# Row maxima in pairs of heads, at two places of a step, and PSUM banks by longest disuse

### What is the reference?

```python
qk = jnp.where(causal, jnp.einsum('bthd,bshd->bhts', qh, kh), -jnp.inf)   # first branch; the second is alike
attn = jax.nn.softmax(qk, axis=-1)
qkv = jnp.einsum('bsdh,bhts->bthd', vh, attn)
...
top1 = jnp.argmax(logits, axis=-1).reshape(-1)                            # second branch: experts
act = u1 * jax.nn.sigmoid(u2)
...
return x + s * silu(f)
```

### Which lines change?

The kinds of units, their number, their matmuls and their reductions stay. What differs:

- `spread_maxima` places pairs (heads 0 and 2, or 1 and 3, of one item), so a step has 0, 1 or 2 pairs. Over the 214 steps that have any, 140 have one and 74 have two; before, 30 steps had four units, 87 three, 96 two and 3 one.
- `maxima_at` returns the first pair, issued between `scores(n, 0)` and `scores(n, 1)`, and the rest, issued after `values` and `turn`. Nothing stands between `scores(n, 1)` and `values` any more.
- `max_pair` issues both halves of every kind; it waits for both banks before its first matmul. Each unit's semaphore is raised by the last matmul of its own half; before, a paired kind raised both at its end.
- `half` is gone: rows 0 to 63 always come first.
- `turn` and all works up to step 286 take the longest unused of the banks 4, 5 and 7, in place of bank 7.
- `project_first` waits for the last use of its bank.
- On VectorE the first pair's reductions come before `copy_out` and `normalise`, the second pair's behind them.

```diff
-UNIT_HALF, UNIT_PAIR = (0, 1, 0, 1), (0, 0, 1, 1)
+UNIT_PAIR = (0, 0, 1, 1)
...
             while u < UNITS and (n == end - 1 or done * total < own * work):
-                for _ in range(2 if paired(u // HG) else 1):
-                    out[n].append((a, u // HG, u % HG))
-                    done += item_width(u // HG) + GAP
-                    u += 1
+                out[n].append((a, u // HG, u % HG))
+                done += 2 * (item_width(u // HG) + GAP)
+                u += 2
...
 def maxima_at(n):
     u = MAXIMA[n] if n < N else []
...
-    x = cut((len(u) + 2) // 3)
-    y = cut(max(x, (len(u) + 2) // 3 + (len(u) + 1) // 3))
-    return u[:x], u[x:y], u[y:]
+    return u[:1], u[1:]
...
     def oldest():
+        if n >= TAIL:
+            return 7
         return min((4, 5, 7), key=lambda bank: max(i for i, use in enumerate(out) if use[1] == bank))
...
-            out.append((("turn", ended(n - LAG - 1)), 7, "D"))
+            out.append((("turn", ended(n - LAG - 1)), oldest(), "D"))
...
-            elif (name, k) in [w for ws in FRONT_AT.values() for w in ws]:
-                out.append(((name, k), (4, 5, 7)[free % 3], "A" if name in ("X", "AV") else "D"))
-                free += 1
             else:
-                out.append(((name, k), 7, "A" if name in ("O", "G", "H", "E", "L") else "D"))
+                out.append(((name, k), oldest(), "A" if name in ("X", "AV", "O", "G", "H", "E", "L") else "D"))
...
+                banks = [PS[:, BANK["unit", u + e], :] for e in range(2)]
                 for e in range(2):
                     free(("unit", u + e))
...
+                pieces = PIECES_OF.get(kind, ((kind, 0, BPC),))
+                for q0, k0, n in pieces:
+                    for e in range(2):
+                        rows = slice(64 * e, 64 * e + STACK)
                         for r in range(0, P, STRIP):
                             q = q0 * P + r
-                            last[e] = pe.matmul(PS[r:r + STRIP, BANK["unit", u + e], col0:col0 + n * P],
...
+                            last = pe.matmul(banks[e][r:r + STRIP, col0:col0 + n * P], QA[rows, b, c, pr, q:q + STRIP],
+                                             KA[rows, b, kc, pr, k0 * P:(k0 + n) * P],
+                                             start=not diagonal, stop=not diagonal or q0 == BPC - 1)
+                        if q0 == pieces[-1][0]:
+                            last.then_inc(s_mm, 1)
...
-                for e in (1 - half[0], half[0]):
+                for e in range(2):
...
-                parts = maxima_at(n)
-                for p in range(2):
-                    if n < N:
-                        scores(n, p)
-                    for unit in parts[p]:
-                        max_unit(unit)
+                first, later = maxima_at(n)
+                if n < N:
+                    scores(n, 0)
+                for unit in first:
+                    max_pair(unit)
+                if n < N:
+                    scores(n, 1)
                 if 0 <= n - LAG < N:
                     values(n - LAG)
                 if ended(n - LAG - 1) is not None:
                     turn(ended(n - LAG - 1))
-                for unit in parts[2]:
-                    max_unit(unit)
+                for unit in later:
+                    max_pair(unit)
```

More of the change, by code:

```diff
@@ L272, in bank_uses @@
             out.append((("values", 0), 6, None))
-        parts = maxima_at(n)
-        for u in (*parts[0], *parts[1]):
-            out.append((("unit", unit_number(u)), oldest(), "M"))
+        first, later = maxima_at(n)
+        for u in first:
+            for e in range(2):
+                out.append((("unit", unit_number(u) + e), oldest(), "M"))
         if ended(n - LAG - 1) is not None:
-            out.append((("turn", ended(n - LAG - 1)), 7, "D"))
-        for u in parts[2]:
-            out.append((("unit", unit_number(u)), oldest(), "M"))
+            out.append((("turn", ended(n - LAG - 1)), oldest(), "D"))
+        for u in later:
+            for e in range(2):
+                out.append((("unit", unit_number(u) + e), oldest(), "M"))
         for name, k in works(n):
@@ L298, with last_use @@
 READ = {r: {key: i for i, key in enumerate([k for k, b, x in USES if x == r])} for r in ("A", "D")}
+def last_use(bank):
+    return [key for key, b, reader in USES if b == bank][-1]
 def before_use():
@@ L1010, in turn_k, with max_pair @@
                              RK, ID).then_inc(s_fl, 1)
-            half = [1]
-            def max_unit(unit):
+            def max_pair(unit):
                 a, item, hh = unit
                 c, kind, kc = ITEMS[item]
-                b = SLOT_OF[a] % NBUF
+                b, u, pr = SLOT_OF[a] % NBUF, unit_number(unit), UNIT_PAIR[hh]
+                diagonal = kind == "diagonal"
                 if hh == 0 and item == FIRST_ITEM[c]:
                     loaded(SLOT_OF[a], c)
[L1020 to L1040, removed]
+                banks = [PS[:, BANK["unit", u + e], :] for e in range(2)]
                 for e in range(2):
@@ L1044, in max_pair @@
                     pe.wait_ge(s_cm, 1)
-                    for e in order:
+                    for e in range(2):
                         for r in range(0, P, STRIP):
-                            pe.matmul(PS[r:r + STRIP, BANK["unit", u + e], :].rearrange("p (j s) -> p j s", s=P),
+                            pe.matmul(banks[e][r:r + STRIP, :].rearrange("p (j s) -> p j s", s=P),
                                       MASK[64 * e:64 * e + 64, M_EYE:M_EYE + STRIP],
@@ L1050, in max_pair @@
                                       .broadcast_to([64, BPC, P]), start=True, stop=False)
[L1051 to L1054 removed]
+                col0 = 0
+                pieces = PIECES_OF.get(kind, ((kind, 0, BPC),))
+                for q0, k0, n in pieces:
+                    for e in range(2):
+                        rows = slice(64 * e, 64 * e + STACK)
                         for r in range(0, P, STRIP):
                             q = q0 * P + r
[L1057 to L1060 removed]
+                            last = pe.matmul(banks[e][r:r + STRIP, col0:col0 + n * P], QA[rows, b, c, pr, q:q + STRIP],
[3 more added lines that the diff above has]
+                            last.then_inc(s_mm, 1)
                     col0 += n * P
[L1062 to L1064 removed]
             def loaded(slot, c):
@@ L1644, in _ @@
             for n in range(END):
-                parts = maxima_at(n)
-                for unit in (*parts[0], *parts[1]):
-                    max_unit(unit)
+                first, later = maxima_at(n)
+                for unit in first:
+                    max_pair(unit)
                 if ended(n - LAG) is not None:
```

41 lines of the change are left out of this document (13 added, 28 removed).

### What does the profiler show before the change?

How to read it: one execution, slowest core, us unless ns; L and a number is a source line. 1 busy time by engine, 2 the same in 40 slices (tenths; PEclk the granted TensorE clock), 3 DMA queues, 4 the chain that set the end, 5 groups by cost and what they waited for, 6 DMA issues and landing times.

```text
span 759.6 us, 31292 instructions
## 1 busy us (share of the span) xinstructions
PE 652.9 (86%) x13575; PEld 221.9 (29%) x13575; DVE 530.0 (70%) x1174; ACT 572.6 (75%) x682; POOL 185.0 (24%) x358
## 2 busy tenths in 40 slices
PE   2287888989999999999889999988887899899993
PEld 1132222222223322321322222233222222355542
DVE  6886442788887667777678888867877788355426
ACT  1166878779887898889787988866776797888881
POOL 5272304101031103110311032010221255135340
PEclk9989989999999999999999999999999999999996
DMA  4112224204112000100120002000000052345522
GB/s 132 47 57 61 64 82 144 69 4 94 48 49 65 10 3 26 48 11 2 38 65 4 3 19 64 22 3 3 3 4 2 3 187 77 82 142 156 162 86 71
DMA packets 36580, 41.99 MB, mean 55 GB/s; under 512 B 6508, under 2 KB 26988, under 8 KB 36444
## 3 DMA queue, kind: packets, MB, share of 16 engines
q1 hardware_dynamic: 34772, 36.81, 16.5%
q0 software_dynamic: 1248, 2.57, 1.0%
q10 hardware_dynamic: 424, 0.62, 0.3%
HBM read 29.41 MB, written 10.24 MB: 52 GB/s over the span
## 4 chain that ended last, share of the span: by engine, by line
PE 50%; DVE 14%; ACT 14%; issue 11%; SPq 7%; DMA 3%; POOL 0%; POOLq 0%; ACTq 0%; DVEq 0%
PE PS L1114 20%; ACT PR L957 13%; PE PS L1092 12%; PE PS L983 6%; PE PS L1030 5%; DVE MP L1437 4%; DVE MP L1434 3%; PE PS L1057 3%; SPq L564 3%; SPq L565 3%; PE PS L1047 1%; PE PS L1124 1%; DMA k_shared<-WORKQ 1%; SPq L567 1%; DMA k_parts<-WORKK 1%
## 5 line engine op out<-in xcount | busy, mean ns | idle before, releaser
L957 ACT ACTIVATE PR<-PS 128x1024 f32<-128x1024 f32 (+1 forms) x576 | 525.3, 978 | 85.3 <-PE PS L1092 81.5
L1114 PE MATMUL PS<-PR,VA 128*18 128x512 f32 (+3 forms) x2560 | 294.0, 541 | 2.5 <-DVE OT L1458 1.3
L1437 DVE TENSOR_REDUCE MP<-PS 128x1 f32<-128x512 f32 x384 | 246.9, 685 | 57.6 <-PE PS L1030 54.9
L1092 PE MATMUL PS<-QA,KA 58*32 58x512 bf16 (+3 forms) x5120 | 233.4, 355 | 28.1 <-ACT PR L957 20.5
L767 POOL TENSOR_SCALAR_AFFINE_SELECT PR<-PR 128x256 f32<-128x256 f32 x256 | 102.1, 418 | 419.1 <-ACT PR L957 415.5
L1434 DVE TENSOR_REDUCE MP<-PS 128x4 f32<-128x512 f32 (+2 forms) x192 | 106.5, 599 | 47.2 <-PE PS L1057 46.8
L1030 PE MATMUL PS<-KA,QA 56*32 56x512 f16 x1536 | 131.9, 380 | 0.8 <-DVE MP L1437 0.4
L1092 PEld LDWEIGHTS PS<-QA,KA 58*32 58x32 f16 x5120 | 66.3, 90 | 198.5 <-ACT PR L957 174.5
L1114 PEld LDWEIGHTS PS<-PR,VA 128*18 128x18 f32 x2560 | 46.9, 97 | 106.8 <-issue 97.8
L1030 PEld LDWEIGHTS PS<-KA,QA 56*32 56x32 bf16 x1536 | 34.7, 89 | 68.0 <-DVE MP L1437 44.5
L1057 PE MATMUL PS<-KA,QA 56*32 56x128 f16 (+1 forms) x2048 | 38.3, 230 | 8.7 <-DVE MP L1434 8.2
(11 more groups left out here) (183 smaller groups left out, 409.2 us busy)
## 6 DMA issues: line engine op xcount, KB each, us to landing
WORKQ<-in_W SPq DMA_DIRECT2D x16, 450.0 KB, 3.4
QA<-q_parts SPq DMA_DIRECT2D x124, 48.0 KB
WORKK<-in_W SPq DMA_DIRECT2D x7, 450.0 KB, 4.1
KA<-k_parts SPq DMA_DIRECT2D x64, 48.0 KB
q_parts<-WORKQ SPq DMA_DIRECT2D x4, 384.0 KB, 2.7
q_parts<-WORKK SPq DMA_DIRECT2D x4, 384.0 KB, 3.8
expert_tokens<-ZERO SPq DMA_DIRECT2D x1, 1483.5 KB, 10.5
KA<-k_shared SPq DMA_DIRECT2D x60, 24.0 KB
```

The source lines that it names most:

```text
L957: act.activation(PR[:, (2 * n + p) % RING, :, 0:w], PS[:, 2 * p:2 * p + 2, 0:w], ACT.Exp)\
L1092: last = pe.matmul(PS[r:r + STRIP, 2 * p + e, start:start + CH - q0], KA[rows, b, kb // BPC, 0 if ffn else p, key:key + STRIP], QA[rows, b ...
L1114: last = pe.matmul(PS[STRIP * hh:STRIP * hh + 2 * VW, 6, q0:CH], VA[:, slot % 2, kb, hh, VW * (1 - place):VW * (3 - place)], PR[:, (2 * n ...
L1437: dve.reduce_max(MP[:, row + kind, kc:kc + 1], bank, AX).then_inc(s_mr, 1)
```

### How long did it take before?

| | |
|---|---|
| median of 3 runs | 762.82 us (761.13 to 763.27) |
| the profiled execution | 761.33 us, its span 759.6 us |
| TensorE, matmuls | 652.9 us busy (86%) |
| ScalarE | 572.6 us busy (75%) |
| VectorE | 530.0 us busy (70%) |
| GpSimd | 185.0 us busy (24%) |
| granted TensorE clock | 0.98 of 2.4 GHz over the span, 1.00 from 150 to 700 us |

### Faster or slower?

Run time went down by 1.0%.

| | before | after |
|---|---|---|
| median | 763.05 us (761.13 to 764.36, 4 runs) | 755.02 us (753.95 to 756.45, 4 runs) |
| ratio of medians | | 0.9898, 95% interval 0.9869 to 0.9927 |
| profiled execution, its span | 761.33 us, 759.6 us | 754.17 us, 752.4 us |
| TensorE, matmuls | 652.9 us | 634.0 us |

The change saves 8 us. I had forecast 769 us and given "faster" 0.24; the measurement lies inside the range of 750 to 782, on the wrong side of no change.

What follows compares the result with a forecast made beforehand. TensorE's order inside a loop over two steps was taken as the bound, with VectorE close behind. Terms 11.6 - 1.7 - 3.8 = +6.1 us on 762.8 gave 769 us; range 750 to 782.

Steps and rivals of the forecast that it cites:

- The loop of two steps, and steps of one pair: With no unit between second scores and values, two steps take 3.86 us instead of 4.08, 1.93 a step.
- The second pair's new wait: In steps with two pairs, TensorE stands 0.8 us for a bank before the next first pair; such a step costs 2.77 us.
- Over the program, +9.9 us for the pairs: Plain steps: +11.6 us from 77 dense ones and -1.7 us from 42 in the sparse span two.
- The paired kinds: Steps with paired kinds of units: the wait only changes place, nothing counted; bounds -0.3 and +0.3 us for each of some 30.
- The longest-unused bank avoids the wait: Turns and works no longer wait for a unit just put into bank 7; half of 7.5 us taken, -3.8.
- Mostly covered by waits on the works' chain, so I count nothing: Steps 192 to 234, with the second branch's works: a double's 2.77 us is mostly covered, so nothing counted.
- The front and the expert stage keep their order: nothing.: Front and expert stage: no time change counted, as their order stays.
- The rule on PSUM: Tiling speeds up TensorE but not PSUM evacuation; parallel tiles alone would save 42 us over 192 pairs, giving 720.
- A: Rival: the 0.8 us wait before pairs falls into idle time, a double costs 2.15 us; 750, half hidden 759; chance 0.21.
- B: Rival: at turns and works the next pair waits for both reductions, 0.6 us more; 777 to 784 us; chance 0.18.

Runs made afterwards that it cites:

- pairs_only: The changed kernel with turns and works back in bank 7 from step 34 on and the first projection's old wait; 771.90 us, ratio 1.011 to the kernel before.
- banks_only: The kernel before with the new bank rule alone, single units staying in their three places; 749.31 us, ratio 0.9815 to the kernel before.
- seven_in_works: The changed kernel with bank 7 for turns and works in steps 192 to 235 only; 770.14 us, ratio 1.0083 to the kernel before.
- two_none_one: banks_only with a step's first two units behind the first scores, none behind the second, the rest behind the values; 737.17 us, ratio 0.9657 to the kernel before.

### Why was the prediction wrong?

- **The loop of two steps, and steps of one pair.** Right. 1.93 us forecast, 1.92 seen (605.06 to 606.98); the sparse stretch 36.1 forecast, 36.0 seen.
- **The second pair's new wait.** Right in place and number (some 60 places; 63), a little large in size: 0.8 us forecast, 0.66 seen. Not all 63 are new: 19 of them wait for the reduction of a paired kind, and paired kinds had such waits before (14.7 us with their masks, 11.2 after). The dense stretch 31.3 forecast, 31.2 seen.
- **Over the program, +9.9 us for the pairs.** Right in sign and nearly in size. In the steps that it covered (34 to 192 and 237 to 257) `pairs_only` is 8.6 us above the kernel before and the changed kernel 7.2. The +9.0 of the whole holds 3.0 us of the works' stretch too, and small differences of the other sign elsewhere (1.5 us of them ahead of the values of step 34). My 159 dense steps are 157 by the spans, which changes the sum by 0.2 us. The paired kinds, bounded at -9 to +9, were never measured apart.
- **"The longest-unused bank avoids the wait ... I take half, -3.8", with bounds 0 and -7.5.** This is the step that failed. Measured alone the term is -13.6 us on single units and -16.9 on pairs, twice my outer bound. Three things were wrong in it. The bound was the sum of three rows, 7.5 us; with the waits for `normalise`, for VectorE's reading of another work, for the paired kinds' reductions and in front of the works' other lines it is 14.5 us. It was taken from the kernel before, where pairs do not yet lengthen these waits; with them it is 17.2 us. And I halved it for what the next pair loses, though TensorE's standing in front of pairs grew by only 3.8 us while 16.4 went.
- **"Mostly covered by waits on the works' chain, so I count nothing"** for steps 192 to 234. For the pairs alone this was near: their doubles added 3.0 us there with bank 7 (`pairs_only`) and none with the rule, 119.3 us against 119.8 of `banks_only`. But I used it for the stretch as a whole, and this is the second half of the same failure. The chain that was to cover the pairs ran itself through the waits that the bank rule removes, and the stretch fell by 10.4 us. `seven_in_works` shows it: +15.1 us by these steps alone.
- **"The front and the expert stage keep their order: nothing."** Wrong for the expert stage: the order of the work stayed, the banks did not, and that gave 2 us.
- **The rule on PSUM.** The 720 us by the tiling rule's speed alone was far off, and the pairs gave none of it: `pairs_only` is slower than before. Another page has the rule that I should have weighed: the Trainium skill, Perfetto Trace Analysis, Optimizing Tensor Performance (Matmuls), says to rotate independent groups of matmuls through different PSUM banks so that reading one bank overlaps the next group. The trace agrees: 17.2 us of standing in front of turns and works in `pairs_only`, 0.8 in the changed kernel.
- **The rivals.** A's time, 750 to 759, came true by another mechanism: its wait was not hidden. Against A I had read VectorE as idle until the reduction of the earlier trace rows began; the trace has it busy with the reduction before (406.27 to 406.96), so that reading was wrong, though the wait came as forecast. B, a work that takes the next pair's bank, had at most 3.8 us of TensorE's standing, below its 8 to 15. What I had no rival for was a bank term above 7.5 us. The time fell inside the range only because the range reached for A.

### What carries over to other kernels?

Where one bank serves uses with different readers, add up every wait in front of it, over all lines and all releasers, and see stretch by stretch what stands behind the late result before any of it is called covered. A stretch that is costed at nothing because a chain covers it must be looked at again for what else the change does to that chain. And where a diff holds two independent parts, run each alone: here +9 and -17 hid a version 6 us better, and the wait of the losing part, followed up, led to one 20 us better.

### What was not expected of the chip?

A pair of heads on the two halves of the rows had no gain over singles in any order tried here (747.3 us at best, 749.3 for `banks_only` and 737.2 for `two_none_one`). In `two_none_one` the scores start 0.01 us after a single unit (597.96, 597.97), as their first head takes the idle half, and then last 0.60 us instead of 0.41. So the half left idle by a single unit had been in use already, and the joint wait of a pair gives that up; splitting it was worth 6.3 us.
